# A selection taken when the visit ahead has ended, the closing visit's first, and fewer VectorE steps in the trips of a graph and expert layer

### Which function is being tuned?

```python
x1 = x + gnn(layernorm(x))            # summed = segment_sum(xn[src], dst); agg = summed / max(deg, 1)
                                      # out = concat([xn, agg]) @ weight; out /= norm(out); out += bias
h = layernorm(x1)
logits = h @ gate_w + gate_b; probs = softmax(logits); idx = argmax(probs); prb = probs[idx]
pos = running count of the expert's tokens; kept = pos < C      # C = 977 places per expert
y = (relu(h @ w1[idx] + b1[idx]) @ w2[idx] + b2[idx]) * (prb * kept)
out = x1 + nan_to_num(y, 0, 1e4, -1e4)
```

### What does the change do?

The selection of a quad's closing visit is made ahead of that of its crossing visits, so TensorE waits for one selection more before a crossing visit, and a crossing visit's selection is made when the visit ahead of it has ended. The block numbers of a quad are loaded as a pair for each quad, behind the selection, in place of eight registers once per trip. The copies of the gather indices go from VectorE to ScalarE, two quads at a time. The Newton step of the row's norm goes to ScalarE, as do the copy of the routed row and a multiplication of the output bias by the gate. Routing takes the largest logit instead of the largest probability, in five steps instead of nine. TensorE's pieces are placed in other steps of the visits, VectorE's chains in another order, and `xl` gets a buffer of its own.

```diff
-                if j == 0:
-                    pool.wait_ge(idx_ready, t * QS + (k + 1))
+                if j == 0 and k % 2 == 0:
+                    pool.wait_ge(idx_ready, t * 2 + (k // 2 + 1))
...
+            def gather_rows(t, half):
+                act.activation(idx[:, half * 2 * TQ:(half + 1) * 2 * TQ].rearrange("p (q j) -> p q j", j=TQ),
+                               src_t[:, ds(t * QS + half * 2, 2), :], ACT.Copy).then_inc(idx_ready, 1)
...
-            def late_trip(t, node=True, prev=True, known=None):
+            def late_trip(t, node=True, prev=True, next_node=True, next_known=None):
                 c = chunks(t)
-                if node and known is None:
-                    act.load([blk], ntab[0:1, ds(t, 1)])
-                    known = act.snap(blk, min_val=0, max_val=NB - 2)
                 if prev:
                     act.wait_ge(xl_ps, t + 1)
                     act.activation(cat_t[:, 0:KD, :], ps_a[:, 0:KD, :], ACT.Copy).then_inc(xlt_ready, 1)
-                if node:
-                    prepare_node(t, known)
-                if prev:
                     exponent(t)
+                    out_bias(c)
...
+            def out_bias(c):
+                act.wait_ge(ys_in, 32 * c)
+                act.activation(b2_b[:, :], b2_b[:, :], ACT.Identity, scale=ys[:, C_GATE:C_GATE + 1]
+                               ).then_inc(bias_ready, 1)
+
             def exponent(t):
                 act.wait_ge(logit_ready, t + 1)
-                act.activation(g8[:, 1, :], g8[:, 0, :], ACT.Exp, bias=sm[:, 16:17],
-                               accum_out=sm[:, 17:18]).then_inc(exp_ready, 1)
+                act.activation(g8[:, 1, :], g8[:, 0, :], ACT.Exp, scale=-1.0, bias=sm[:, 16:17],
+                               accum_out=sm[:, 17:18])
+                if not isinstance(t, int):
+                    act.wait_ge(disp_out, 16 * t)
+                act.activation(sent[:, :], row[:, :], ACT.Copy).then_inc(exp_ready, 1)
...
-                rsqrt_start(sm[:, 2:3], sm[:, 0:1], sm[:, 1:2]).then_inc(norm_ready, 1)
-
-            def hidden(c, e):
-                for h in range(2):
-                    act.wait_ge(hid_ps, 2 * c - 1 + h)
-                    act.activation(hid[:, h * 512:(h + 1) * 512], ps_h[:, h * 512:(h + 1) * 512],
-                                   ACT.Copy).then_inc(hid_ready, 1)
+                rsqrt_start(sm[:, 2:3], sm[:, 0:1], sm[:, 1:2])
+                act.drain()
+                act.activation(sm[:, 3:4], sm[:, 0:1], ACT.Identity, scale=sm[:, 2:3])
+                act.drain()
+                act.activation(sm[:, 4:5], sm[:, 3:4], ACT.Identity, scale=sm[:, 2:3])
+                act.drain()
+                act.activation(sm[:, 5:6], sm[:, 4:5], ACT.Identity, scale=-0.5, bias=half3[:, :])
+                act.drain()
+                act.activation(sm[:, 6:7], sm[:, 5:6], ACT.Identity, scale=sm[:, 2:3]).then_inc(norm_ready, 1)
...
-            def trip(t, chunk=True):
+            def trip(t, chunk=True, next_known=None):
                 c = chunks(t)
-                act.load([blk], ntab[0:1, ds(t, 1)])
                 act.wait_ge(xl_ps, t + 1)
                 act.activation(cat_t[:, 0:KD, :], ps_a[:, 0:KD, :], ACT.Copy).then_inc(xlt_ready, 1)
-                prepare_node(t, act.snap(blk, min_val=0, max_val=NB - 2))
+                gather_rows(t, 1)
...
+                    out_bias(c)
                 exponent(t)
                 row_norm(t)
                 if chunk:
-                    hidden(c, e)
+                    hidden(c, 0)
+                act.wait_ge(count_ps, t + 1)
+                gather_rows(t + 1, 0)
+                if chunk:
+                    hidden(c, 1)
+                    relus(c, e)
                 next_row(t)
-
-            with act.Fori(0, C0) as t:
+                prepare_node(t + 1, next_known)
...
             def quad(t, k, between):
-                pe.reg_mov(b, regs[2 * k])
-                with pe.While(lambda: pe.snap(b) < pe.snap(regs[2 * k + 1])):
-                    pe.wait_ge(sel_ready, pe.snap(n) + 1)
+                pe.reg_mov(b, ends_of[0])
+                with pe.While(lambda: pe.snap(b) < pe.snap(ends_of[1])):
+                    pe.wait_ge(sel_ready, pe.snap(n) + 2)
                     pe.wait_ge(acc_done, pe.snap(n) + 2)
                     visit(t, k, (k + 1) % 2, False)
...
-                def load_quads():
-
-                    pe.load(next_regs, qtab[0:1, ds(t * QS + QS, QS), :])
-
-                def turn_quads():
-                    for now, then in zip(regs, next_regs):
-                        pe.reg_mov(now, then)
+                def load_quad(k):
+                    pe.load(ends_of, qtab[0:1, ds(t * QS + k, 1), :])
...
                             if prev:
-                                pe.wait_ge(row_ready, t + 1)
+                                pe.wait_ge(count_read, t + 1)
...
-                plan = [[steps((prev, gate), (chunk, load_expert)),
+                plan = [[steps((prev, gate), (chunk, load_expert), (quads, load_quad, 1)),
+                         steps((node, cat_transposes)),
+                         steps((chunk, xc_transposes)),
+                         steps((node, linear, 0))],
+                        [steps((node, linear, 1), (quads, load_quad, 2)),
                          steps(),
-                         steps((node, cat_transposes), (chunk, xc_transposes)),
-                         steps()],
-                        [steps((node, linear, 0)),
-                         steps((node, linear, 1)),
-                         steps((chunk, up, 0)),
-                         steps()],
-                        [steps((prev, counts), (chunk, up, 1), (quads, load_quads)),
+                         steps(),
+                         steps((chunk, up, 0))],
+                        [steps((prev, counts), (quads, load_quad, 3)),
+                         steps((chunk, up, 1)),
                          steps((chunk, hid_transposes, 0)),
-                         steps((chunk, hid_transposes, 1)),
-                         steps((chunk, down, (0, 1)))],
-                        [steps((chunk, down, (2, 3))),
+                         steps((chunk, hid_transposes, 1))],
+                        [steps((chunk, down, (0, 1)), (quads, load_quad, 4)),
+                         steps((chunk, down, (2, 3))),
                          steps((chunk, down, (4, 5))),
-                         steps((chunk, down, (6, 7))),
-                         steps((node, xl_transposes), (quads, turn_quads))]]
+                         steps((node, xl_transposes), (chunk, down, (6, 7)))]]
...
-            def quad_rows(q, k):
-
-                dve.tensor_copy(idx[:, k * TQ:(k + 1) * TQ], src_t[:, ds(q, 1), :]).then_inc(idx_ready, 1)
...
-            def select_quad(t, k):
-                dve.reg_mov(b, regs[2 * k])
-                with dve.While(lambda: dve.snap(b) < dve.snap(regs[2 * k + 1])):
+            def turn(t, k):
+
+                lo, hi = ends_of[k % 2]
+                dve.reg_mov(b, lo)
+                with dve.While(lambda: dve.snap(b) < dve.snap(hi)):
                     to = dve.snap(b, min_val=0, max_val=NB - 1)
                     q = dve.snap(t * QS + k, min_val=0, max_val=NQ)
                     dve.drain()
+                    if k == 0:
+                        dve.wait_ge(cat_ready, t + 1)
                     dve.wait_ge(visit_done, dve.snap(n) + 2)
                     select(q, (k + 1) % 2, to)
                     add((k + 1) % 2, dve.snap(pending, min_val=0, max_val=NB - 1))
                     dve.reg_mov(pending, b)
                     dve.reg_add(n, n, 1)
                     dve.reg_add(b, b, 1)
-                to = dve.snap(b, min_val=0, max_val=NB - 1)
-                q = dve.snap(t * QS + k, min_val=0, max_val=NQ)
-                dve.drain()
-                dve.wait_ge(visit_done, dve.snap(n) + 1)
-                select(q, k % 2, to)
-
-            def add_last(t, k):
-
+                dve.drain()
+                if k == 0:
+                    dve.wait_ge(cat_ready, t + 1)
                 dve.wait_ge(visit_done, dve.snap(n) + 2)
                 add((k + 1) % 2, dve.snap(pending, min_val=0, max_val=NB - 1))
                 dve.reg_mov(pending, b)
                 dve.reg_add(n, n, 1)
-
-                quad_rows(t * QS + k + 3, (k + 3) % QS)
+                dve.drain()
+                select(dve.snap(t * QS + k + 1, min_val=0, max_val=NQ), (k + 1) % 2,
+                       dve.snap(ends_of[(k + 1) % 2][1], min_val=0, max_val=NB - 1))
+                dve.load(ends_of[k % 2], qtab[0:1, ds(t * QS + k + 2, 1), :])
...
                 def s2():
                     dve.tensor_reduce(sm[:, 22:23], g8[:, 6, :], AX, ALU.max)
+                    dve.wait_ge(exp_ready, t + 1)
+                    dve.reciprocal(sent[:, C_GATE:C_GATE + 1], sm[:, 17:18])
...
-            def new_row(t):
-
-                dve.wait_ge(norm_ready, t + 1)
```

(205 more changed lines are left out.)

50 lines of the change are left out of this document (27 added, 23 removed).

### What does the profiler show before the change?

How to read it: one execution, slowest core, us unless ns; L and a number is a source line. 1 busy time by engine, 2 the same in 40 slices (tenths; PEclk the granted TensorE clock), 3 DMA queues, 4 the chain that set the end, 5 groups by cost and what they waited for, 6 DMA issues and landing times.

```text
span 1393.3 us, 29269 instructions
## 1 busy us (share of the span) xinstructions
PE 1115.9 (80%) x4989; PEld 816.6 (59%) x4990; DVE 868.6 (62%) x3856; ACT 464.3 (33%) x1360; POOL 907.8 (65%) x931
## 2 busy tenths in 40 slices
PE   1066766789889898989888898989888898987786
PEld 1054545566666666666666666666666666654454
DVE  8645454666666666666666666666666666665443
ACT  3511212233333333333333333333333333334333
POOL 3177666677777777777777777777777777741101
PEclk9999898999999999999999999999999999999999
DMA  8686868444444444443433434343434434421111
GB/s 246 201 277 210 261 212 256 130 128 117 132 121 124 128 120 130 115 132 115 127 114 113 120 111 122 109 127 110 122 110 118 118 109 122 113 80 43 43 42 35
DMA packets 113601, 183.38 MB, mean 132 GB/s; under 512 B 21419, under 2 KB 84448, under 8 KB 113584
## 3 DMA queue, kind: packets, MB, share of 16 engines
q0 software_dynamic: 43328, 109.52, 27.3%
q1 hardware_dynamic: 70256, 73.69, 17.7%
HBM read 155.29 MB, written 35.83 MB: 137 GB/s over the span
## 4 chain that ended last, share of the span: by engine, by line
DVE 29%; PE 25%; DVEq 21%; issue 18%; DMA 3%; ACT 2%; SPq 0%; ACTq 0%; POOLq 0%; POOL 0%
PE ps_q L726 13%; DVEq L1301 6%; PE ps_h L792 6%; DVE sel L1037 6%; PE ps_t L800 2%; DVEq L1108 2%; DVE acc L1046 2%; DVEq L894 2%; DMA b_b<-in_L_ffn_b 2%; PE ps_b L811 2%; DVEq L1037 1%; DVEq L1064 1%; DVE row L1150 1%; DMA out<-ys,node_i 1%; DVE idx L1033 1%
## 5 line engine op out<-in xcount | busy, mean ns | idle before, releaser
L461 POOL DMA_INDIRECT ring<-xn_d,idx x784 | 788.2, 1005 | 314.6 <-issue 167.9
L726 PE MATMUL ps_q<-ring,sel 128*128 128x257 f32 x1952 | 580.2, 404 | 155.0 <-DVE sel L1037 122.6
L726 PEld LDWEIGHTS ps_q<-ring,sel 128*128 128x128 f32 x1952 | 344.5, 194 | 295.6 <-issue 237.6
L1037 DVE SCALAR_TENSOR_TENSOR sel<-lane,block,dst_t 128x512 f32<-128x512 bf16 x245 | 184.4, 753 | 132.8 <-issue 76.6
L811 PE MATMUL ps_b<-w_sb,hid_t 128*128 x832 | 213.8, 386 | 16.0 <-ACT hid_t L626 16.0
L1046 DVE TENSOR_TENSOR acc<-acc,ps_q 128x257 f32 x245 | 103.3, 422 | 176.8 <-issue 171.0
L792 PE MATMUL ps_h<-w_sb,hid_t 128*128 x416 | 199.7, 607 | 6.2 <-ACT hid_t L594 6.2
L811 PEld LDWEIGHTS ps_b<-w_sb,hid_t 128*128 128x128 f32 x832 | 153.7, 190 | 48.7 <-issue 30.0
L621 ACT ACTIVATE hid<-ps_h 128x512 f32<-128x512 f32 x104 | 62.1, 597 | 190.4 <-PE ps_h L792 190.4
L626 ACT ACTIVATE hid_t<-ps_t,b_t 128x128 f32<-128x128 f32 x416 | 112.9, 383 | 31.7 <-PE ps_t L800 31.7
L792 PEld LDWEIGHTS ps_h<-w_sb,hid_t 128*128 128x128 f32 x416 | 75.5, 192 | 66.9 <-issue 64.7
(11 more groups left out here) (194 smaller groups left out, 1227.4 us busy)
## 6 DMA issues: line engine op xcount, KB each, us to landing
w_sb<-in_L_ffn_w SPq DMA_DIRECT2D x32, 512.0 KB
ring<-xn_d,idx POOLq DMA_INDIRECT x784, 2.9
disp_d<-hid SPq DMA_DIRECT2D x8, 1040.0 KB, 7.9
xs<-disp_d SPq DMA_DIRECT2D x53, 130.0 KB
ys<-disp_d SPq DMA_DIRECT2D x53, 130.0 KB
b_b<-in_L_ffn_b SPq DMA_DIRECT2D x53, 128.0 KB
xb<-in_x SPq DMA_DIRECT2D x51, 128.0 KB
out<-row SPq DMA_DIRECT2D x51, 128.0 KB
```

The source lines that it names most:

```text
L461: pool.indirect_dma_start(ring[:, (k % 2) * TQ + j, 0:D], None, xn_d[:, :], bass.IndirectOffsetOnAxis(ap=idx[:, k * TQ + j:k * TQ + j + 1] ...
L726: mm = pe.matmul(ps[:, 0:AW], sel[:, s, j, :], ring[:, (k % 2) * TQ + j, 0:AW], start=(j == 0), stop=(j == TQ - 1), skip_group_check=True)
L1037: dve.scalar_tensor_tensor(out=sel[:, s, :, :], in0=lane[:, :].rearrange("p (j m) -> p j m", j=1).to_broadcast((P, TQ, P)), scalar=block0[ ...
```

### What were the times without the change?

| | |
|---|---|
| time, median of 3 runs | 1403.67 us (1400.21 to 1405.26) |
| the profiled execution's own time | 1395.16 us |
| its span | 1393.3 us |
| TensorE matmul busy | 1115.9 us, 80% |
| VectorE busy | 868.6 us, 62% |
| ScalarE busy | 464.3 us, 33% |
| GpSimd busy | 907.8 us, 65% |
| 784 gathers on GpSimd, line 461 | 788.2 us, 1005 ns each |
| 245 selections on VectorE, line 1037 | 184.4 us, 753 ns each |
| chain of waits: VectorE, TensorE, VectorE's queue, issue | 29%, 25%, 21%, 18% |
| chain of waits, the queue at line 1301 (load of eight registers) | 6% |

### What did the forecast say?

GpSimd was taken to set the pace through the quads, closely followed by the VectorE and TensorE loop. Gains of 8 us (steady part), 9 (eight trips ahead) and 2 (after the quads) made -19, 1403.7 to 1385 us; range 1361 to 1402.

### Faster or slower?

Run time went up by 8.5%.

The changed kernel takes 1524.10 us (median of 8 runs, 1520.35 to 1526.21) against 1403.73 us: 8.5% slower, ratio 1.0853 with a 95% interval of 1.0837 to 1.0869. Predicted were 1385 us and a range of 1361 to 1402. The profiled span grew from 1393.3 to 1519.9 us, the mean granted clock of TensorE fell from 0.977 to 0.887, and VectorE's busy time did fall, from 868.6 to 788.1 us.

The account below looks back on a forecast made before the run.

Parts of the forecast that it names:

- TensorE's waits for selections go, and VectorE's work shrinks: Quads, 700 to 1000 us: TensorE waits 28.4 us for selections; load cut into pairs behind a selection, VectorE steps dropped.
- some 2 us per trip come off the loop of VectorE and TensorE: Trips through the quads: the load in pairs, dropped VectorE steps and earlier next-node operands save some 2 us per trip.
- GpSimd sets the pace, with a fixed gap of 0.30 us, and little can be gained: Quads, 700 to 1000 us: GpSimd's work plus fixed gaps fill 296.7 of 300 us, leaving 3.3 us of true waiting.
- where I had 19: Whole kernel: the predicted gain of 19 us, from 1403.7 to 1385 us.
- the 11 us that I had as the most: Steady part, about 975 us: GpSimd's true waiting allows a gain of at most 11 us, of which 8 were taken.
- The eight first trips: The eight trips ahead of the steady part: 16.5 us of waiting before 130 gathers, of which 9 us were taken as gain.
- Gathers may hide waiting: GpSimd's gathers, 1.01 us each on average: if part is hidden waiting, it shrinks too, the way to much less time.
- The tail gains 2 us: Node trips after the quads: fewer short VectorE steps, but one ScalarE step more for the scaled bias, together -2 us.
- The strongest way to slower, indices late from ScalarE: Index copies on ScalarE come late for gathers: 0.5 us waiting in each of 49 trips, +25 us, giving 1418 us.

### Why was the prediction wrong?

The main cause of the slowdown: the change lets VectorE select a crossing visit only when the chain of work ahead of it is done, and it lengthens that chain, by putting two more pieces of work beside the new row: the choice of the chunk of tokens that TensorE takes next, and the slot to which GpSimd scatters the routed row. A crossing visit is the extra visit of a quad that runs into the next block; its selection now comes after that of the quad's closing visit, the one for the last of its blocks. TensorE has nothing to do for 3.7 us in each steady trip; behind that its granted clock is 0.50 for 5.6 us, and the trip takes 27.3 instead of 24.0 us. Moving the choice alone back beside the routing gave 1416 us instead of 1524. Filling TensorE's idle time with matmuls whose product nobody reads, with VectorE as late as before, kept the clock up and gave 1431 us with the trip at 24.5: 93 of the 120 us hang on the clock. With the old order of selections and the old places of the choice and the slot put back, and all else as changed, the kernel took 1390.8 us against 1402.5 before.

Point by point, with what was predicted first:

- *TensorE's waits for selections go, and VectorE's work shrinks.* Both happened: the waits of 28.4 us per 300 us are gone, and VectorE's busy time fell by 80 us. **The step that failed is the conclusion drawn from it, that some 2 us per trip come off the loop of VectorE and TensorE.** One wait of 3.7 us per trip came instead (40.2 us per 300 us), and the trip grew by 3.3 us. I summed removed steps and did not lay the new order of VectorE's work beside the visits: the order of the selections and the new places of the choice and the slot stood in no term of the sum, and so were put at nothing without a reason. A selection taken when the visit ahead has ended comes when VectorE gets to it: here 3.0 us after that end (824.2 to 827.2 us), not 0.2 us as before (805.25 to 805.45 us).
- *The lower clock* was in no term of the sum. Ten matmuls that take 2.44 us at full clock take 4.65 us, and the next four 1.87 instead of 1.03: some 3 us per trip, nearly the whole lengthening of 3.3. Filling the wait took 2.8 us off the trip. And in the kernel with the choice moved back, two neighbouring trips with the same wait of 2.9 us took 23.7 us with the clock up and 26.4 with it down.
- *GpSimd sets the pace, with a fixed gap of 0.30 us, and little can be gained.* The gap held in every run. With the old order and places put back, what was left of the change gained 11.7 us, where I had 19; the gain is all in the steady trips (24.0 to 23.3, 39 of them 16 us shorter in sum, more than the 11 us that I had as the most). Three of these trips take 27 to 29 us, where none takes over 24.8 in the kernel before; in the first two TensorE and GpSimd wait up to 4.5 and 5.4 us, and why was not looked for. The eight first trips, where I took 9 us, sum to 190.7 us against 189.8: no gain.
- *Gathers may hide waiting.* In part so: with the old order and places put back, one instruction of GpSimd takes 0.96 us (430.44 us for 448 between 420 and 1000 us) instead of 1.02 (442.94 for 435). That is 1.0 us over the 18 of a trip, more than the 0.7 us the trip gained. Why it shrank was not tried.
- *The tail gains 2 us.* It lost: from the last gather's start to the end it took 159.4 us before, 168.9 after, 166.4 with the old order and places put back. The trips there with a chunk alone go from 10.2 to 10.5 us, where ScalarE's scaling of the bias, 0.51 us, comes between transfer and result; the first of them takes 15.1 us instead of 10.1, and why was not looked for.
- *The strongest way to slower, indices late from ScalarE.* The danger was that GpSimd finds no gather indices. That wait exists, 0.57 us per trip with the ordinary gap of 0.30 in it, so 0.27 us. Over 49 trips that is 13 us at most, and it wasn't the cause. I looked for the danger at the engine that sets the pace and not at the wait that the change itself makes.

Putting the order of selections back alone did not mend it (1519 us). Then VectorE idles 3.9 us per trip ahead of the crossing (43.0 us in 11 cases), runs the long chain afterwards, and GpSimd waits up to 3.7 us for the slot. Changing the order alone in the kernel before was worse still, 1618 us, with VectorE waiting another 3.8 us per trip for ScalarE. What costs is a long chain next to the crossing, on either side: behind the selection it delays GpSimd, ahead of it TensorE. With the old order and the choice alone moved back, 1420 us remain, so there too the choice is the larger part. The new order with both the choice and the slot in their old places was not run. How much of the 1519 us is the clock (0.92 between 420 and 1000 us) and how much the waits was not isolated.

### What carries over to other kernels?

When an in-order engine serves another at fixed points, write its program and the other's visits side by side, and ask at each point what stands ahead of the item that the other needs; removed steps count only after that. An idle stretch of TensorE can have two prices, itself and the matmuls at half clock behind it (here 0.5 and 2.8 us per trip), so read the granted clock behind each long wait. And work that has slack (here the choice of the next chunk) belongs beside short chains, not in the longest one.

### What did the runs show of the hardware?

- The clock made the cost jump. With the choice moved back, TensorE idled 2.8 to 3.0 us at 34 crossings between 300 and 1180 us; the granted clock of the next 5 us was 1.00 behind 29 of them, 0.50 behind three and 0.66 behind two, so the length of the wait alone did not decide it. In the changed kernel, with 3.7 us idle, it was 0.50 for the next 5 us behind every such wait from 300 to 1140 us. With the order alone changed in the kernel before, 4.4 us idle, it was 0.50 in one trip and 0.66 in the next, in turns.
- Matmuls whose product nobody reads kept the clock up: 3.74 us of them per trip took 93 us off a kernel of 1524 us.
- The gap ahead of a gather or scatter on GpSimd was never seen under 0.30 us in these stretches, in any of the kernels; longer gaps were waits.
